# Another order of VectorE's work at the third network's front and in the fourth's feature loop

## The edit

At the end of the second network VectorE centers two tiles instead of seven, takes the last sum, makes the low part of tile 0, then does the statistics of the last tile, center 2, the low part of tile 1, and centers 3 to 6; the last three tiles are scaled within the front's loop. The low part of the weights is made by GpSimd. ScalarE makes two high parts ahead of its square root. In the feature loop VectorE and ScalarE copy a tile's products before they split the tile after next, and TensorE turns that tile after the third of the current tile's six products.

```diff
@@ GpSimd
             pool.wait_ge(root_made, 2 * NT)
             pool.memset(tT, 1.0).then_inc(acc_cleared, 1)
+            pool.wait_ge(gw_split, GW_HIGH)
+            pool.wait_ge(mix_step, MIX_MADE)
+            pool.tensor_tensor(gw_lo, gw_raw, gw_hi.bitcast(F32), op=ALU.subtract).then_inc(gw_split, 1)
             next_phase(pool)
@@ ScalarE
-            act_front_high(act, 0)
+            for n in range(2):
+                act_front_high(act, n)
             act_sqrt(act, "sqrt_act", rstd[:, NT - 3:NT])
-            act_front_high(act, 1)
...
                     if k not in F_DVE:
                         act.wait_ge(f_made, KD * n + k + 1)
                         act.copy(fr[n][:, k], bank[F_BANKS[k]][0:P, 0:FW]).then_inc(r_taken, 1)
-                    if k == 1 and n + 2 < NT:
-                        act_front_high(act, n + 2, 1)
+                if n + 2 < NT:
+                    act_front_high(act, n + 2, 1)
@@ TensorE
                     ins.then_inc(f_made, 1)
-                if n + 2 < NT:
-                    pe_front_turn(pe, n + 2, 1)
+                    if k == 2 and n + 2 < NT:
+                        pe_front_turn(pe, n + 2, 1)
@@ VectorE
                         if d == NT - 1:
-                            dve_scale(dve, chain, node_b, node_b, range(NT - 3))
-                            dve.wait_ge(gw_split, GW_HIGH)
-                            dve.wait_ge(mix_step, MIX_MADE)
-                            dve.tensor_tensor(gw_lo, gw_raw, gw_hi.bitcast(F32), op=ALU.subtract).then_inc(gw_split, 1)
+                            dve_root(dve, chain, range(NT - 3))
+                            for e in range(2):
+                                dve_center(dve, node_b, node_b, e)
...
-                if c == 1:
-                    dve.wait_ge(sum_taken, 2 * NT)
-                    dve_stats(dve, chain, node_b, NT - 1)
-                    dve_moments(dve, chain, range(NT - 3, NT))
             dve_front_low(dve, 0)
-            dve_scale(dve, chain, node_b, node_b, range(NT - 3, NT))
+            dve.wait_ge(sum_taken, 2 * NT)
+            dve_stats(dve, chain, node_b, NT - 1)
+            dve_moments(dve, chain, range(NT - 3, NT))
+            dve_center(dve, node_b, node_b, 2)
             dve_front_low(dve, 1)
+            for e in range(3, NT - 3):
+                dve_center(dve, node_b, node_b, e)
             dve.wait_ge(dinv_loaded, 16)
...
             for n in range(NT):
+                if n == 1:
+                    dve_scale(dve, chain, node_b, node_b, range(NT - 3, NT))
                 dve_t_copy(dve, n)
...
             for n in range(NT):
                 if n + AHEAD < NT:
                     dve_center(dve, node_b, node_b, n + AHEAD)
-                if n + 2 < NT:
-                    dve_front_low(dve, n + 2, 1)
                 for k in F_DVE:
                     dve.wait_ge(f_made, KD * n + k + 1)
                     dve.tensor_copy(fr[n][:, k], bank[F_BANKS[k]][0:P, 0:FW]).then_inc(f_taken, 1)
+                if n + 2 < NT:
+                    dve_front_low(dve, n + 2, 1)
```

## The computation

```python
edge_index = jnp.stack([src, dst])
x = _layernorm(x + gat(x, edge_index, ...))               # first network
x = _layernorm(x + rgcn(x, edge_index, edge_type, ...))   # second network
x = _layernorm(x + gcn_net(x, edge_index, edge_weight, ...))   # third
x = _layernorm(x + gat_res(x, src, dst, ...))             # fourth

# third network, its front and first layer
h = relu(x @ Wd + bd) @ Wu + bu + x
h = relu(_gcn(h, W1, b1, row, col, edge_weight))   # begins with h @ W1
h = _gcn(h, W2, b2, row, col, edge_weight)

# fourth network, its features
hv = h.reshape(n, H, DIN)
ft = einsum('nhd,od->nho', hv, W)
a1, a2 = sum(ft * attn_l, -1), sum(ft * attn_r, -1)
res = einsum('nhd,od->nho', hv, W_res)
```

## The kernel as it stood

| | us |
|---|---|
| median of 3 runs | 3329.59 |
| lowest and highest | 3328.38, 3330.79 |
| the profiled execution's own time | 3332.2 |
| its span in the profile | 3330.5 |
| PE busy (matmuls) | 3145.3 (94%) |
| DVE busy | 2148.8 (65%) |
| ACT busy | 1321.9 (40%) |
| POOL busy | 935.8 (28%) |

### One profiled run, no edit

One profiled execution on the slowest core, in us unless ns is written; L12 is line 12 of the kernel. 1 busy time (PEld: TensorE's weight loads), 2 busy tenths in 40 slices (PEclk: granted clock), 3 DMA queues, 4 the chain that ended last, 5 costly groups with the idle time before them and its releaser, 6 DMA issues.

```text
span 3330.5 us, 60889 instructions
## 1 busy us (share of the span) xinstructions
PE 3145.3 (94%) x20517; PEld 2962.7 (89%) x20517; DVE 2148.8 (65%) x3924; ACT 1321.9 (40%) x2485; POOL 935.8 (28%) x993
## 2 busy tenths in 40 slices
PE   6998999999998999999998999999998989799998
PEld 6886778888887999999997999999997978799997
DVE  8898556667676631106886821116887876599998
ACT  1354233333333121114445621114445530588885
POOL 1103634443555430004455600004445600000000
PEclk9998999999998999999998999999999989799997
DMA  3134344223222344337776653337776733100001
GB/s 84 47 95 133 113 134 104 71 61 111 53 59 59 85 134 137 99 94 229 242 242 208 215 156 104 96 97 227 244 241 215 227 91 62 24 24 15 23 15 47
DMA packets 166768, 392.60 MB, mean 118 GB/s; under 512 B 34970, under 2 KB 104135, under 8 KB 166561
## 3 DMA queue, kind: packets, MB, share of 16 engines
q0 software_dynamic: 47200, 173.39, 17.3%
q1 hardware_dynamic: 81876, 153.76, 16.7%
q10 hardware_dynamic: 37484, 62.75, 6.2%
HBM read 290.42 MB, written 99.38 MB: 117 GB/s over the span
## 4 chain that ended last, share of the span: by engine, by line
PE 73%; DVE 14%; issue 5%; ACT 4%; DMA 2%; DVEq 1%; ACTq 0%; POOL 0%; SPq 0%; POOLq 0%
PE bank L803 10%; PE bank L2062 10%; PE bank L2064 10%; PE bank L2063 10%; PE bank L1092 6%; PE bank L1918 4%; PE bank L825 4%; PE bank L1988 4%; DVE arena L883 3%; PE bank L897 3%; PE bank L1112 3%; PE bank L914 3%; PE bank L2147 2%; DVE arena L889 2%; DMA arena<-y_late,idx_slot 2%
## 5 line engine op out<-in xcount | busy, mean ns | idle before, releaser
L2062 PE MATMUL bank<-w_hi,xT_hi 128*125 128x384 f32 x1920 | 650.6, 339 | 0.0
L2064 PE MATMUL bank<-w_hi,xT_lo 128*125 128x384 f32 x1920 | 648.9, 338 | 0.0
L2063 PE MATMUL bank<-w_lo,xT_hi 128*125 128x384 f32 x1920 | 648.8, 338 | 0.0
L1719 ACT COPY arena<-bank 125x384 f32<-125x384 f32 x320 | 153.8, 480 | 793.8 <-PE bank L2064 762.5
L959 POOL DMA_INDIRECT arena<-y_early,edges x204 | 229.7, 1126 | 817.5 <-DMA y_late<-arena 320.2
L1033 DVE SCALAR_TENSOR_TENSOR row_lo<-arena,edges,row_hi 128x768 fp32r<-128x768 f32 x300 | 304.1, 1014 | 125.7 <-ACT row_hi L1002 84.1
L2534 DVE CAST w_hi<-w_raw 128x2304 fp32r<-128x2304 f32 x35 | 47.6, 1360 | 517.6 <-PE bank L2064 511.6
L877 ACT ACTIVATE arena<-arena,low 125x1250 f32<-125x1250 f32 x170 | 227.7, 1339 | 329.4 <-DVE low L889 329.4
L2062 PEld LDWEIGHTS bank<-w_hi,xT_hi 128*125 128x125 f32 x1920 | 356.8, 186 | 0.0
L2063 PEld LDWEIGHTS bank<-w_lo,xT_hi 128*125 128x125 f32 x1920 | 356.7, 186 | 0.1
L2064 PEld LDWEIGHTS bank<-w_hi,xT_lo 128*125 128x125 f32 x1920 | 356.4, 186 | 0.1
(11 more groups left out here) (386 smaller groups left out, 6493.4 us busy)
## 6 DMA issues: line engine op xcount, KB each, us to landing
y_early<-arena SPq DMA_DIRECT2D x200, 180.0 KB
w_raw<-in_L_gnn_W_dram ACTq DMA_DIRECT2D x30, 1152.0 KB, 6.4
arena<-own_mask_d SPq DMA_DIRECT2D x50, 585.9 KB
y_late<-arena SPq DMA_DIRECT2D x120, 180.0 KB
h_d<-arena ACTq DMA_DIRECT2D x40, 250.0 KB
arena<-in_L_gnn_W_dram SPq DMA_DIRECT2D x5, 1536.0 KB, 10.6
arena<-h_d ACTq DMA_DIRECT2D x30, 250.0 KB
arena<-s_d SPq DMA_DIRECT2D x11, 585.9 KB
```

The lines of the kernel that those rows point to most:

```text
L2062: pe.matmul(b, xT_hi[:, k, v], w_hi[:, h, k], start=(k == 0), stop=False)
L2063: pe.matmul(b, xT_hi[:, k, v], w_lo[:, h, k], start=False, stop=False)
L2064: ins = pe.matmul(b, xT_lo[:, k, v], w_hi[:, h, k], start=False, stop=(k == KD - 1))
```

## Expected

TensorE was taken to set the time at both places, waiting for VectorE's in-order list. Savings of 6 us at the front and about 6 us in the feature loop made 12 us, giving 3317.5 us, range 3313.5 to 3323.5.

## On the chip

The kernel needs nearly the same time, 0.39% less.

The kernel with the change takes 3315.3 us (median of 12 runs, 3310.54 to 3326.57) against 3328.95 us before (12 runs beside them, 3318.51 to 3336.36): a ratio of 0.9961, 95% interval 0.9951 to 0.9971, so 9.7 to 16.3 us less. The profiled execution took 3313.1 us, its span is 3311.3 us.

The account below looks back on a forecast made before the run.

Parts of the forecast that it names:

- two waits of TensorE for VectorE's list: Third network's front and feature loop: TensorE waits for VectorE's in-order list; about 6 us saved at each, 12 us together.
- forecast 6.2 us earlier, 6 counted: Front: TensorE turns tile 1 at about 2678.4 instead of 2684.67, 6.2 us earlier; 6 us entered the sum.
- forecast 3.8 us and ready in time: Front: GpSimd makes the weights' low part in 3.8 us, beginning about 2667 and ending before the first product.
- The forecast's unlikely slow end: Both places: GpSimd's subtraction doubles, delaying 10 us; the turn costs 0.8 us a tile; about 3334 us, slower given 0.03.
- forecast 3.5 us a tile: Feature loop: splitting 1.61 us, turn and nine products 1.8, start 0.1; 0.7 us less a tile, about 6 us in all.
- Nothing behind was to give it back: Behind both places: no transfer seen that anything waits for, so both savings should reach the end, 12 us.

Follow-up runs that it names:

- the front's part alone: The change with its three feature-loop edits taken back, so only the new front order and GpSimd's weights' low part stay; 3322.31 us against 3328.34, ratio 0.9982.
- the loop's part alone: The kernel before with only the feature-loop edits (copies first, turn after the third product), front as before; 3321.21 us, ratio 0.9973.

## Looking back

### Why the prediction was right, and which terms were off

The forecast was 3317.5 us, 12 us less, from two waits of TensorE for VectorE's list. Measured: 3315.3 us, 13.0 us less (ratio 0.9961, 0.9951 to 0.9971). The mechanism held at both places; that the sum came so near is in part luck. In the profiles the two savings that it priced were 10.5 us and not 12 (5.34 at the front, 5.15 in the loop at the same clock). Two gains through TensorE's clock that it did not have, 1.49 us behind the front and 2.0 in the loop's first tile, filled the gap.

**Main cause.** VectorE runs its instructions in order, and at two places the one that TensorE waited for stood behind others that nobody needed yet. At the third network's front that was the low part of tile 0, behind five centers, the weights' low part and the last statistics; in the feature loop it was the copy that frees a bank, behind the low part of a tile that is needed only later. With the front's part alone the kernel took 3322.31 us against 3328.34 (ratio 0.9982, 0.9966 to 0.9998) and the front was 4.8 us shorter; with the loop's part alone it took 3321.21 us (0.9973, 0.9959 to 0.9987) and the loop was 5.15 us shorter, while the other place kept its length. Each part works without the other, and together they make the result: the product of their ratios is 0.9955, the change has 0.9961.

**Front: forecast 6.2 us earlier, 6 counted.** TensorE's turn of tile 1 came 6.03 us earlier, counted from the same instruction (11.86 us behind the take of the ninth tile's sum before, 5.83 after). Of that 5.34 us arrived at the 600 matmuls of the third network's sums, which follow the front. The 18 products of tile 0 took 3.92 us instead of 3.23 in the chain, since TensorE ran more of them at half clock: the turn started 6.03 us sooner, but the granted clock rose from 0.50 to 1.00 only 4.46 us sooner (15.24 us behind the same take before, 10.78 after). The forecast had no term for that. The sums gave 1.49 us back: before, their first 7.3 us ran with a granted clock of 0.77, after with 1.00. That belongs to the front's part: the four profiles with it show 70.23 us for the sums, the four without it 71.70 to 71.72.

**The weights' low part on GpSimd: forecast 3.8 us and ready in time.** It took 3.80 us and was ready 9.7 us before the first product. The forecast's unlikely slow end had it take twice as long beside VectorE and delay the last sums by 10 us. What occurred is the other way round, it held VectorE up: an instruction that lasts 1.01 us elsewhere took 4.16 us beside it. On the path this cost nothing in the profile after, because the last gathered rows came later: VectorE began their low part 1.08 us behind the start of their high part, as before. With the front's part alone it was 1.45 us, so 0.37 us were lost. With the weights' low part back on VectorE, behind the low part of tile 0, the front was 0.84 us longer and no VectorE instruction there was stretched. So GpSimd and VectorE do stand in each other's way, and the price was far below the forecast's slow end.

**Loop: forecast 3.5 us a tile, measured 3.71.** The round is what the forecast said: high part and low part, the turn, nine products. The low part ended 1.62 us behind the high part's start (1.61 forecast), the turn and the products took 1.93 us (forecast 1.8), and the steps between them 0.16 (0.1). So a tile saves 0.54 us and not 0.7, and the loop 5.15 us at the same clock, not 6. In the profile of the change it saved 7.16 us, because its first tile ran at full clock; with the loop's part alone, at half clock, 5.15.

**What the forecast did not see: the turn inside the tile takes back a good part of what the copies give.** It counted the two moves in the loop as one, and had a cost of the turn's new place (0.8 us a tile) only in its slow end. With the turn put back behind all six products the period was 2.81 us, TensorE was busy 27.65 of the 27.70 us from the turn of tile 1 to the last product, and the loop was 7.0 us shorter than with the change: the turn's new place costs 0.90 us a tile of the 1.44 that the order of the copies gives. Whether the time falls by as much is not resolved (3312.32 us, median of 7 runs, interval 0.9928 to 0.9968 of before). The turn alone, with the copies in their old place, gave 4.40 us a tile against 4.25 before. The turn of tile n + 2 needs the banks of tile n + 1's turn, which are free only when that tile's low part is made, 1.6 us behind the products of tile n - 1: behind the third product of tile n (1.1 us) TensorE comes too early and stands, behind the sixth (2.2 us) it does not. The faster form lay in the forecast's own terms: 1.6 us of splitting is less than a tile's eighteen products, 2.56 us by those terms (3.08 us for the turn and all of them, 1.8 for the turn and half of them) and 2.2 measured.

**Nothing behind was to give it back, and nothing did.** The sums behind the front and the stretch between the two places kept their length or got shorter. The profile after also shows the part of the program from the fourth network's attention on 8.6 us shorter, with full clock near its start where before it had half. The whole of it cannot be part of the measured 13.0 us: the front, the sums and the loop make 14.0 us, within the interval of 9.7 to 16.3, and with it they make 22.6, outside. The mean granted clock of each timed execution says the same. The profiled execution before had 0.968 and the one after 0.973, but 26 executions of the kernel before lie between 0.963 and 0.973 with a median of 0.970, and the 12 after between 0.967 and 0.973 with a median of 0.972. So the two profiles differ by more than the kernels commonly do. How often the attention starts at half clock in either kernel stays open, since the timed executions give only the mean over the whole; a share of a few us of it in the 13.0 is not excluded.

### What to carry to other kernels

In an in-order engine's list, put first what frees a resource of the bottleneck engine, and last what is needed only a tile later; the trace names the place as idle time of TensorE that a short VectorE instruction ends. Where a change moves two things, work out the period for each move alone: one of them may carry the whole gain and the other a cost. Take a profile's sum by stretches before believing the difference of two spans, for a stretch that the change does not touch can differ too: here one was 8.6 us shorter, with a mean granted clock of 0.92 instead of 0.54 in 23.4 us of it.

### What the runs showed of the hardware

A GpSimd instruction and a VectorE instruction on SBUF operands can exclude each other. In the profile after, a VectorE instruction with two SBUF inputs that started 0.45 us behind GpSimd's subtraction lasted 4.16 us instead of 1.01: the subtraction's remaining 3.35 us and 0.81 more. With the front's part alone VectorE was first, and both stretched in turn (timeline):

```profile
2665.35 1.01 DVE L1033 SCALAR_TENSOR_TENSOR lo_more<-arena,edges,hi_more 128x768 fp32r<-128x768 f32 x1
2665.65 4.45 POOL L1509 TENSOR_TENSOR gw_lo<-arena,gw_hi 128x1680 fp32r<-128x1680 f32 x1 [6.25 <-PE bank L696]
2666.27 3.91 DVE L1031 TENSOR_SCALAR pick<-iota_row,edges 128x125 fp32r<-128x125 f32 x1
```

GpSimd's 4.45 us are its 3.80 us and 0.65 of waiting for the instruction that VectorE had begun; then a VectorE instruction of 0.28 us took 3.91. Not every VectorE instruction is held: before the change, two with one operand in a bank ran within GpSimd's subtraction of 3.45 us (from 2814.54) and took no longer than elsewhere, 1.02 us for the pair:

```profile
2814.87 1.02 DVE L2680 TENSOR_TENSOR arena<-arena,bank 125x384 f32<-125x384 f32 x2 [0.95 <-PE bank L2166]
```

The Trainium skill ("SBUF — State Buffer", SBUF: two separate sides) says that the two share a port pair by an exclusive lock held for a whole instruction, so that the other blocks fully; the lengths of 4.16, 4.45 and 3.91 us agree. The Trainium skill ("GPSIMD Engine Reference", Engine selection) puts GpSimd at about twice VectorE's time for elementwise instructions with two inputs; here it was 3.80 us against 1.90 for the same 1680 columns.

The granted clock at the attention's start was 0.50 to 0.58 for 23.4 us before and 0.82, then 1.00, after, at the two levels of 1.2 and 2.4 GHz, though TensorE had been busy the same 6.25 us of the 13.5 us ahead of it (granted clock 0.65 and 0.75) and was busy all the time in it (23.33 and 23.44 us). The eight profiles show between 120 and 199 matmuls in that stretch. What decides it isn't settled here.
